# Attention and feed-forward: another order in the loop over heads, packed staging tiles, and a rewritten feed-forward part

### What is the reference?

```python
def attn(x, Wq, Wkv, Wo, bo):              # x: (4, 1024, 128)
    q, k, v = heads(x @ Wq), heads(x @ Wkv[:, :1024]), heads(x @ Wkv[:, 1024:])
    s = einsum('bhid,bhjd->bhij', q * 64 ** -0.5, k)
    p = where(causal_mask, 0.0, exp(s - max(s, axis=-1)))
    out = einsum('bhij,bhjd->bhid', p, v) / (sum(p, axis=-1) + 1e-8)
    return merge(out) @ Wo + bo

def ffn(x, W_r, W_k, W_v, mu_r, mu_k):
    x_prev = x shifted by one token, zero first
    xr = mu_r * x + (1.0 - mu_r) * x_prev
    xk = mu_k * x + (1.0 - mu_k) * x_prev
    r = sigmoid(xr @ W_r.T)
    k_act = square(relu(xk @ W_k.T))
    return r * (k_act @ W_v.T)

x = layernorm(x + attn(x, ...))
x = layernorm(x + ffn(x, ...))
```

### What was edited?

In the loop:

- A unit of P, transposed, is packed: the second tile of a unit takes only its own columns, where before each tile had the unit's full width with a gap, cleared by a memset. Each of the 32 DMAs of a pair then writes one contiguous run in each partition (3840 bytes in unit 3, before 4 runs of 1024).
- The first transposes of a tile come ahead of v's projection, the second half's output projection at tile 2 in place of 0, the first P*V group at tile 5 of its own pair (before tile 7, its evacuation at tile 0 of the next), the other two at tiles 6 and 7 of the next pair (before 5 and 6).
- q's and k's projections are evacuated into three places in place of two. ScalarE and GpSimd do some of this work between the two heads of a tile.

In the feed-forward part:

- k's mix of a token and the one before it is made by two matmuls with scaled weights; only r's mix remains on VectorE.
- relu is on VectorE, the square and the sum with the residual on GpSimd; half of the first norm and all of the second are on ScalarE (the last batch's second is shared).
- Batches 0 to 2 are started ahead of the last pair's output, with three separate PSUM tiles of two banks each (`sums_in`, `tokens_in`, `gate_in`).

```diff
-UNIT_COLS = [(2 * u + 2) * 32 for u in range(UNITS)]
-UNIT_AT = [16 * sum(UNIT_COLS[:u]) for u in range(UNITS)]
+HEAD_COLS = [(4 * u + 3) * 32 for u in range(UNITS)]
+UNIT_COLS = [2 * cols for cols in HEAD_COLS]
+UNIT_AT = [4 * sum(UNIT_COLS[:u]) for u in range(UNITS)]
...
-SPLIT_AT = {1: 0, 2: 1, 3: 2, 4: 3}
+SPLIT_AT = {0: 0, 2: 1, 4: 2, 5: 3}
+TURN_FIRST = (1, 3, 4)
+OUT1_AT = 2
...
-        full = [x1t[:, 1:1 + HALF], x1t[:, 1 + HALF:1 + N]]
+        full2 = sb("full2", [P, HALF])
+        full = [x1t[:, 1:1 + HALF], x1t[:, 1 + HALF:1 + N], full2[:, :], x1t[:, 1:1 + HALF]]
...
+        def place_of(t, a):
+            at = a * HEAD_COLS[t // 2] + t % 2 * 32 * t
+            return slice(at, at + 32 * (t + 1))
...
-            for n in range(2):
-                pool.memset(stage[n][:, :], 0.0).then_inc(s_gaps, 1)
...
             for p in range(ALL_PAIRS):
                 for t in range(TILES):
+                    mask(p, t, 0)
+                    if t == 1 and 1 < p:
+                        norm(p - 2, 1)
+                    if t == 5 and 0 < p:
+                        add_out(p - 1, 0)
+                    if t == 6 and 1 < p:
+                        add_out(p - 2, 1)
+                    mask(p, t, 1)
+                    if t == 3 and 0 < p:
+                        norm(p - 1, 0)
+                    if t in SPLIT_AT and p + 1 < ALL_PAIRS:
+                        split(p + 1, SPLIT_AT[t])
...
+            for b in range(B):
+                square(b)
+                add_gated(b)
+                if b == 0:
+                    norm(LAST, 1)
+                if b == 1:
+                    add_out(LAST, 1)
...
+            for b in range(B):
+                if b + 1 < B:
+                    deviations(b + 1, 0)
+                    first_norm(b + 1)
+                if b == 0:
+                    take_out(LAST, 0)
+                if b == 1:
+                    take_values(LAST, 2)
+                gates(b)
+                if b == 0:
+                    take_values(LAST, 1)
+                if b == 1:
+                    take_out(LAST, 1)
+                if b + 1 < B:
+                    take_tokens(b + 1)
+                deviations(b, 1)
+                second_norm(b)
...
             for p in range(ALL_PAIRS):
                 for t in range(TILES):
+                    evacuate(p, t, 0)
+                    if t == 1 and p > 0:
+                        turn_tile(p - 1, TILES - 1, 1)
+                    evacuate(p, t, 1)
...
+            for b in range(B):
+                if b + 1 < B:
+                    first_moments(b + 1)
+                for c in range(2):
+                    dve.wait_ge(f_k, 2 * b + c + 1)
+                    dve.tensor_scalar(act_k[:, c * HALF:(c + 1) * HALF], tokens_in[:, c * HALF:(c + 1) * HALF],
+                                      0.0, None, ALU.max).then_inc(f_relu, 1)
+                if b + 1 < B:
+                    first_norm(b + 1)
+                for c in range(2):
+                    dve.wait_ge(f_sig, 2 * b + c + 1)
+                    dve.wait_ge(f_v, 2 * b + c + 1)
+                    part = gate[b % 2][:, 4 * c:4 * c + 4, :]
+                    dve.tensor_tensor(part, part, tokens(tokens_in[:, :])[:, 4 * c:4 * c + 4, :], ALU.mult
                                       ).then_inc(f_gate, 1)
+                moments(b, 1, normed[b])
+                if b + 1 < B:
+                    mix(b + 1)
+                factors(b, 1)
+                if b == B - 1:
+                    normed_half(b, 1, normed[b], f_fin[0])
...
+            def project_k(b):
+
+                pe.wait_ge(f_wk, 2)
+                for c in range(2):
+                    pe.wait_ge(f_x1c, 2 * b + c + 1)
+                    for n in range(2):
+                        ins = mm(tokens_in[:, c * HALF:(c + 1) * HALF], ffn_k[:, n, :],
+                                 x1t[:, 1 - n + c * HALF:1 - n + (c + 1) * HALF], start=(n == 0), stop=(n == 1))
+                    ins.then_inc(f_k, 1)
...
+            for p in range(ALL_PAIRS):
                 for t in range(TILES):
+                    scores(p, t)
+                    if t in TURN_FIRST:
+                        turn_tile(p, TURN_AT[t], 0)
+                    if t in V_AT:
                         v_of(p // 2, 2 * (p % 2) + V_AT[t])
...
+                    if t == OUT1_AT and p > 1:
+                        project_out(p - 2, 1)
...
+                    if t == 5:
+                        values(p, 0, (0, 1))
+                    if t == 6 and p > 0:
                         values(p - 1, 1, (2,))
+                    if t == 7 and p > 0:
                         values(p - 1, 2, (3,))
...
+            turn_sums(0)
+            project_out(LAST - 1, 1)
+            turn_normed(0)
+            turn_sums(1)
+            project_out(LAST, 0)
+            for b in range(B):
+                project_k(b)
+                if b == 2:
+                    turn_sums(3)
+                project_r(b)
+                if b == 0:
+                    values(LAST, 1, (2,))
+                project_v(b)
                 if b == 1:
+                    project_out(LAST, 1)
+                if b + 1 < B:
+                    turn_normed(b + 1)
+                if b == 0:
+                    turn_sums(2)
+                    values(LAST, 2, (3,))
```

More of the change, by code:

```diff
@@ L137, in build @@
         recips = sb("recips_sb", [P, 2, 2, TILES])
-        stage = [sb(f"stage{n}", [P, 16 * UNIT_COLS[2 + n]]) for n in range(2)]
-        pt = sb("pt", [P, 16 * sum(UNIT_COLS)])
+        stage = [sb(f"stage{n}", [P, 4 * UNIT_COLS[2 + n]]) for n in range(2)]
+        pt = sb("pt", [P, PT_COLS])
         ot = sb("ot", [P, N])
@@ L152, in build @@
         rstd = [sb(f"rstd{n}", [P, TILES]) for n in range(2)]
+        shift = [sb(f"shift{n}", [P, TILES]) for n in range(2)]
         ps_s = [psum(f"ps_s{n}", [P, N]) for n in range(NSCORES)]
@@ L206, in build @@
         s_pt = sem("s_pt")
-        s_gaps = sem("s_gaps")
         s_moved = [sem(f"s_moved{u}") for u in range(2)]
-        s_pv = sem("s_pv")
-        s_ot = sem("s_ot")
+        s_pv = [sem(f"s_pv{k}") for k in range(3)]
+        s_ot = [sem(f"s_ot{k}") for k in range(3)]
         s_eps = sem("s_eps")
@@ L214, in build @@
         s_rb = sem("s_rb")
-        s_norm = sem("s_norm")
+        s_norm = [sem(f"s_norm{c}") for c in range(2)]
         s_out = sem("s_out")
         s_outc = sem("s_outc")
-        s_yadd = sem("s_yadd")
+        s_yadd = [sem(f"s_yadd{c}") for c in range(2)]
         f_mu = sem("f_mu")
+        f_wk = sem("f_wk")
         f_yt = sem("f_yt")
@@ L225, in build @@
         f_rstd = sem("f_rstd")
-        f_x1 = sem("f_x1")
+        f_shift = sem("f_shift")
+        f_x1 = [sem(f"f_x1{c}") for c in range(2)]
         f_x1t = sem("f_x1t")
@@ L238, in build @@
         f_sum = sem("f_sum")
-        f_fin = sem("f_fin")
+        f_fin = [sem(f"f_fin{c}") for c in range(2)]
         f_w = sem("f_w")
@@ L246, in tokens @@
             return cols.rearrange("p (t c) -> p t c", t=TILES)
-        x1 = [tokens(tile[:, n, :]) for n in (0, 1)]
+        normed = [tokens(y[:, b * N:(b + 1) * N]) for b in range(B)]
         gate = [tokens(tile[:, n, :]) for n in (2, 3)]
[L250 to L253, removed]
+        mix_r = pt[:, 0:N]
+        act_k = pt[:, N:2 * N]
+        sums_in, tokens_in, gate_in = ps_s
         block = ctx.enter_context(nc.Block())
@@ L368, in _ @@
                         split(p + 1, SPLIT_AT[t])
-                    if t == 5 and 0 < p <= ALL_PAIRS:
-                        add_out(p - 1, 0)
+            norm(LAST - 1, 1)
+            add_out(LAST - 1, 1)
+            norm(LAST, 0)
+            add_out(LAST, 0)
+            for b in range(B):
[5 more added lines that the diff above has]
+                    add_out(LAST, 1)
         @block.scalar
@@ L415, in deviations, with take_tokens @@
                 act.activation(dev[half][:, :], mv[half][:, :, 1], ACT.Sqrt, bias=eps_col[:, 0:1]).then_inc(f_dev, 1)
[L417 to L425, removed]
+            def take_tokens(b):
+                for c in range(2):
+                    act.wait_ge(f_x1t, 2 * b + c + 1)
+                    at_least(act, f_k, 2 * b)
+                    at_least(act, f_mix, b)
+                    act.activation(x1t[:, 1 + c * HALF:1 + (c + 1) * HALF], tokens_in[:, c * HALF:(c + 1) * HALF],
+                                   ACT.Copy).then_inc(f_x1c, 1)
+                act.wait_ge(f_mu, 1)
+                act.wait_ge(f_x1c, 2 * b + 2)
+                at_least(act, f_r, 2 * b)
+                act.activation(mix_r, x1t[:, 0:N], ACT.Copy, scale=small[:, 2:3]).then_inc(f_prev, 1)
@@ new lines, in first_norm, with second_norm @@
+            def first_norm(b):
+                act.wait_ge(f_shift, norms_before(b, 0) + 1)
+                for t in range(4, TILES):
+                    ins = act.activation(normed[b][:, t, :], tokens(sums_in[:, :])[:, t, :], ACT.Identity,
```

(102 more changed lines are left out.)

248 lines of the change are left out of this document (109 added, 139 removed).

### What does the profiler show before the change?

The page is one execution under the profiler, slowest core; times in us unless marked ns, Lnnn a source line. Parts: engine busy times, 40 slices in busy tenths (PEclk is TensorE's granted clock), DMA queues, the critical chain, the costliest instruction groups (busy, mean ns, idle before and its releaser), DMA issues.

```text
span 1143.9 us, 21976 instructions
## 1 busy us (share of the span) xinstructions
PE 1042.7 (91%) x7411; PEld 675.9 (59%) x7411; DVE 924.4 (81%) x1588; ACT 735.7 (64%) x1666; POOL 565.8 (49%) x904
## 2 busy tenths in 40 slices
PE   7899999999999999999999999999999999987653
PEld 5566666666666665666666666666666666654432
DVE  5888888888888887888888888888887878887497
ACT  5766666666666676666676766666666666665354
POOL 7355555554555555545555555454555555443100
PEclk9999999999999999999999999999999999999887
DMA  5365566665556666655655666555556666556411
GB/s 154 82 131 125 129 129 146 149 135 126 120 111 128 133 139 148 143 119 117 129 125 125 134 148 148 126 127 114 125 125 131 144 148 141 120 114 136 83 38 37
DMA packets 172497, 142.44 MB, mean 125 GB/s; under 512 B 26849, under 2 KB 167905, under 8 KB 172385
## 3 DMA queue, kind: packets, MB, share of 16 engines
q1 hardware_dynamic: 157984, 123.60, 49.7%
q10 hardware_dynamic: 14400, 17.44, 6.8%
HBM read 21.17 MB, written 2.36 MB: 21 GB/s over the span
## 4 chain that ended last, share of the span: by engine, by line
PE 45%; DVE 23%; issue 12%; POOL 10%; DMA 5%; ACT 2%; SPq 2%; ACTq 1%; DVEq 0%; POOLq 0%
PE ps_s L758 18%; PE ps_x L808 17%; DVE tile L585 12%; DVE stage L596 6%; POOL ot L347 4%; DMA rb<-recips 4%; PE ps_x L819 4%; POOL tile L340 2%; POOL qs L334 2%; PE ps_x L694 2%; PE ps_x L771 2%; SPq L290 2%; PE ps_x L703 1%; POOL qs L332 1%; DVE stats L611 1%
## 5 line engine op out<-in xcount | busy, mean ns | idle before, releaser
L585 DVE TENSOR_SCALAR_CACHE_REDUCE tile<-ps_s 128x1024 f32<-128x1024 f32 x512 | 604.5, 1217 | 175.3 <-PE ps_s L758 173.9
L434 ACT ACTIVATE tile<-tile,neg_max 128x640 f32<-128x640 f32 (+7 forms) x512 | 394.3, 773 | 178.9 <-POOL tile L340 175.2
L758 PE MATMUL ps_s<-ks,qs 64*128 64x512 f32 x3072 | 426.0, 409 | 9.1 <-DVE tile L585 7.0
L340 POOL TENSOR_SCALAR_AFFINE_SELECT tile<-tile 128x128 f32<-128x128 f32 x512 | 148.2, 292 | 426.2 <-DVE tile L585 424.6
L758 PEld LDWEIGHTS ps_s<-ks,qs 64*128 64x128 f32 x3072 | 270.2, 185 | 116.1 <-DVE tile L585 39.3
L808 PE MATMUL ps_x<-pt,vs 128*64 128x256 f32 (+1 forms) x2560 | 270.4, 362 | 2.8 <-DMA pt<-stage 2.8
L596 DVE STREAM_TRANSPOSE stage<-tile 128x640 f32<-128x640 f32 (+3 forms) x256 | 249.7, 1014 | 0.0
L808 PEld LDWEIGHTS ps_x<-pt,vs 128*64 128x64 f32 x2560 | 173.6, 137 | 111.2 <-issue 37.7
L694 PE MATMUL ps_x<-xs,ws 128*128 128x512 f32 x381 | 121.7, 428 | 15.2 <-ACT vs L447 14.5
L347 POOL TENSOR_TENSOR ot<-ot,rb 128x512 f32<-128x512 f32 x64 | 99.2, 1550 | 66.3 <-ACT ot L457 56.1
L771 PE MATMUL ps_x<-ident,tile 128*128 128x128 f32 x640 | 113.8, 284 | 11.9 <-ACT tile L434 10.4
(11 more groups left out here) (73 smaller groups left out, 528.9 us busy)
## 6 DMA issues: line engine op xcount, KB each, us to landing
pt<-stage SPq DMA_DIRECT2D x512, 128.0 KB, 4.6
pt<-stage SPq DMA_DIRECT2D x512, 96.0 KB, 2.2
rb<-recips ACTq DMA_DIRECT2D x64, 256.0 KB, 5.0
out<-y SPq DMA_DIRECT2D x4, 512.0 KB, 3.2
y<-in_L_attn_x SPq DMA_DIRECT2D x3, 512.0 KB, 8.7
pt<-in_L_attn_Wkv SPq DMA_DIRECT2D x2, 384.0 KB, 6.9
pt<-in_L_attn_x SPq DMA_DIRECT2D x2, 256.0 KB, 4.3
wos<-in_L_attn_Wo SPq DMA_DIRECT2D x1, 512.0 KB, 7.1
```

What stands on the lines that cost most here:

```text
L340: pool.affine_select(out=block_of, in_=block_of, compare_op=ALU.is_ge, fill=fill, base=0, pattern=[[-1, P]], channel_multiplier=1).then_in ...
L434: act.activation(cols, cols, ACT.Exp, bias=neg_max[:, at:at + 1], scale=-1.0, accum_out=sums[:, p % 2, a, t:t + 1]).then_inc(s_exp, 1)
L585: dve.tensor_scalar(tile[:, at, :], ps_s[scores_at(p, t, a)][:, :], -SCALE, None, ALU.mult, ALU.min, accum_out=neg_max[:, at:at + 1]).then ...
L758: ins = mm(ps_s[scores_at(p, t, a)][:, c * HALF:(c + 1) * HALF], qs[rows, p % 2, qh, t * P:(t + 1) * P], ks[rows, p % 2, kh, c * HALF:(c + ...
```

### How long did it take before?

| | us |
|---|---|
| median of 3 runs | 1147.69 |
| profiled execution, its time | 1145.66 |
| profiled execution, its span | 1143.9 |
| TensorE busy | 1042.7 (91%) |
| VectorE busy | 924.4 (81%) |
| ScalarE busy | 735.7 (64%) |
| GpSimd busy | 565.8 (49%) |
| last transposes into the staging tile end | 1054.0 |
| first feed-forward matmul of k, batch 0 / batch 3 | 1078.05 / 1125.26 |

### What was predicted before the run?

TensorE was taken to bound the loop and VectorE the rounds at the end. Loop 8, packing and memsets 1, end 19: 1147.7 - 8 - 1 - 19 = 1119.7 us, predicted as 1120, range 1101 to 1137.

### Faster or slower?

Faster: a run takes 1.7% less time than it did.

The changed kernel takes 1128.68 us (median of 4 runs, 1128.0 to 1129.7), the kernel before 1147.06 us beside it (4 runs): ratio 0.9831, 95% interval 0.9811 to 0.9852, so 18.4 us less. The profiled spans are 1127.4 and 1143.9 us, 16.5 us apart. The medians are taken over several executions each; where the time went is read from the spans of the profiled ones. The kernel before varies from 1144.7 to 1151.3 us over its 20 executions beside this kernel and the experiments, the changed one from 1128.0 to 1129.7.

A forecast was written before the change was run, and what follows sets the result against it.

The forecast's parts named there:

- The feed-forward part of batch 0 starts earlier: At the end: batch 0 no longer waits for the last pair's output; k starts near 1064 us, 14 us earlier than 1078.05.
- A round, from one batch's projection of k to the next one's, takes 14 us in place of 15.7: At the end: VectorE, the bound, loses some 5.7 us of work a round; 14 us a round gives 5 us over three.
- The last round stays as long: Last batch's round at the end: about as long as before, as doubled k matmuls eat the shared norm.
- The loop gives 8 us from a third of TensorE's idle time: Loop over 32 pairs: the new order cuts waits for ScalarE and GpSimd; a third of idle time gone, some 8 us.
- Packing the staging tiles: Copies between buffers become contiguous but seldom hold TensorE up; 1 us for them and the dropped memsets.
- The way to slower: Loop: interleaved transposes and copies delay scores' evacuation, TensorE idles 1 us more a pair, about 1160 us; slower given 0.09.

### Why was the prediction right in direction and range, and too hopeful by 8.7 us?

Forecast were 1120 us (1101 to 1137) and a gain of 28; measured were 1128.7 us and a gain of 18.4. The direction, the range, and the place of most of the gain were right; two terms were mis-sized, and the last round was right for a wrong reason.

- **The feed-forward part of batch 0 starts earlier, 14 us.** Right: its first matmul of k moved from 26.5 us to 12.7 us behind the last pair's reciprocal, 13.8 us, to 1061.2 us in the profiled execution, forecast near 1064. This is the main cause of the measured gain. With this one thing undone, the last pair's output finished first, the kernel took 1138.1 us, 9.4 us more: 15.1 us of start lost, 5.8 us of the three rounds won back.
- **A round, from one batch's projection of k to the next one's, takes 14 us in place of 15.7, 5 us in sum.** This step failed: the three rounds fell only from 47.2 to 46.3 us. The step took VectorE for the bound and counted on what it was relieved of. VectorE was the bound before (busy 15.4 of 16.4 us in the second and third round), and the relief had about the forecast size: its busy time in the three rounds fell from 44.1 to 27.5 us. But giving VectorE both norms and the sum back left the time at 1128.3 us, so this relief bought nothing measurable. What held the second round was GpSimd's queue: the squares stood behind the last pair's norm, which waited for ScalarE's evacuation. With the squares put ahead the kernel took 1124.9 us and this round 11.6 us in place of 15.1. The first round fell only from 17.0 to 16.1 us by that; TensorE is busy 15.7 of these 16.1 us, as it still has the last pair's P*V to do. With nothing of the last pair among them the rounds took 13.5 us on average. The prediction counted the early start and the shorter rounds as if they were independent, but the last pair's steps among the rounds cost 5.8 us of the early start, 4.4 of which went when the squares were put ahead.
- **The last round stays as long, as k's doubled matmuls eat what the shared norm saves.** Nearly as long, 19.9 us against 18.6, but not for that reason: k's eight matmuls there last 3.67 us, the four of before lasted 3.78. With the last pair's output finished first they lasted 5.37 us, and the last part was 19.9 us all the same. The gate's sigmoid starts 8.50 us behind k in place of 5.73, as ScalarE finishes the norm of the batch before, 3.2 us, ahead of it. In the last round the forecast counted this work of ScalarE at nothing.
- **The loop gives 8 us from a third of TensorE's idle time.** This step failed too: the loop gave 3.1 us, and a pair went from 32.37 to 32.31 us. The waits that the order aimed at shrank (11.9 us ahead of the q and k projections in 800 us to none, 9.9 us ahead of the output projection to 5.6), but 22.8 us of another came up: transposes that wait for the evacuation of k's first half. TensorE's waits for other engines summed to 29.7 us before and 28.8 us after. In ScalarE's program this evacuation stands behind the issue of two DMAs, 1.2 us. With that issue moved behind it the kernel took 1118.0 us; with the issue ahead of it but behind both exponentials, where the kernel before had it, 1139.4 us. Three places of one issue span 21 us, more than the whole change gained. With the DMAs left at their old place the new loop is slower than the old one: 32.67 us a pair against 32.37.
- **Packing the staging tiles is worth about 1 us with the dropped memsets.** In keeping with the traces, though never run alone and so not shown: the packets fell from 172497 to 74194, the DMA share from 0.61 to 0.55, the loop kept its pace. The pair's first reciprocal came 1.2 us earlier.
- **The way to slower** (late evacuations that let TensorE idle 1 us more a pair) didn't come about in the change, but in kind it is what the runs with the moved DMAs show, with the evacuation of k's projection in place of the scores'.

In the spans of the profiled executions (1143.9 us before, 1127.4 us after, 1137.2 us with the last pair's output finished first) the 16.5 us divide so: 9.8 us is the net worth of the early start (1137.2 - 1127.4), 4.1 us the new feed-forward part without it (from the last reciprocal to the end 88.2 against 92.3 us), and 2.6 us the loop up to the last reciprocal. The last is the least sure: kernels with this same loop ended it up to 1 us apart, and the kernel before varies by more from one execution to the next. Which part of the new rounds makes them 13.5 us (two matmuls for k, squares on GpSimd, banks of their own) was not separated.

ScalarE has two table loads in each round of both kernels, one for the sigmoid and one for the square root, so the change didn't add them. They last 1.28 us each in the traces before and after. The Trainium skill (ScalarE: Activation LUTs, What ACT_TABLE_LOAD costs) puts a load at about 1283 ns, and the traces agree with that duration.

### What carries over to other kernels?

When work is started early so as to overlap a tail, look in each engine's in-order queue for what the tail leaves there, and put the steps that the new critical path needs ahead of those that wait: here that alone was worth 3.8 us. A wait that is taken from the busiest engine tends to return at the next hand-over in the program, so measure the period of the loop and the sum of the waits, not the wait that was aimed at. DMA issue on a compute engine takes its place in the program like any instruction; where it stands ahead of the evacuation that feeds TensorE, it costs what of it no other wait covers, here 0.35 to 0.7 us a pair out of 1.2 us of issue. And work that is moved off the busiest engine has a price on the engine that takes it.

### What did the runs show of the hardware?

Issuing the two spreading DMAs took ScalarE's queue 1.19 us in the changed kernel (0.46 and 0.62 us where they are shown apart), and the engine idled meanwhile unless earlier activations were still running. With the issue moved behind the evacuation of k's first half, that of the first DMA (0.46 us) lay under a running exponential, starting 0.17 us into it, and that of the second showed only as 0.25 us ahead of the next copy:

```profile
632.03 0.60 ACT L525 ACTIVATE ot<-ps_x 128x512 f32<-128x512 f32 x1 [0.25 <-issue]
```

So the same 1.1 to 1.2 us of issue cost the loop 0.35 us a pair more or less by its place alone (31.96, 32.31 and 32.67 us).

Before, TensorE's granted clock fell in the rounds, in which it idled 5.07 to 5.94 us ahead of k's matmuls of batches 1 to 3 for VectorE's mix; in the third round it was 0.71, and k's four matmuls of the last batch took 3.78 us where those of batch 0 took 1.96, about twice as long, as at the lower of its two levels (1.2 and 2.4 GHz). The changed kernel's third round had the full clock, and k's eight matmuls took 3.67 us. So doubling them cost no time against before. Before, then changed:

```profile
1108.90:1125.30 16.40, 9.00 (x45) 6.31 (x45) 15.41 (x58) 8.44 (x11) 0.00 (x0) 0.71 0.10 32
```

```profile
1093.30:1107.50 14.20, 9.67 (x56) 6.93 (x57) 9.51 (x42) 11.14 (x22) 4.53 (x5) 1.00 0.13 39
```

TensorE's granted clock was 0.96 between 1061 and 1107 us, in the changed kernel's rounds, and 0.79 from 1107 to 1127 us, where it was busy 8.18 of 20 us:

```profile
1061.00:1107.00 46.00, 35.94 (x218) 25.62 (x217) 27.52 (x117) 28.37 (x55) 16.05 (x14) 0.96 0.19 47
1107.00:1127.00 20.00, 8.18 (x43) 5.31 (x41) 9.89 (x45) 12.52 (x22) 6.05 (x6) 0.79 0.17 53
```
